# GpSimd waits for a sum before each gather, in a graph attention kernel

**Profiler page.** How to read it: one execution, slowest core, us unless ns; L and a number is a source line. 1 busy time by engine, 2 the same in 40 slices (tenths; PEclk the granted TensorE clock), 3 DMA queues, 4 the chain that set the end, 5 groups by cost and what they waited for, 6 DMA issues and landing times.

```text
span 7463.3 us, 134395 instructions
## 1 busy us (share of the span) xinstructions
PE 5337.5 (72%) x43507; PEld 3908.6 (52%) x43507; DVE 3548.7 (48%) x8385; ACT 1350.5 (18%) x4274; POOL 3471.2 (47%) x3708
## 2 busy tenths in 40 slices
PE   2577777777757777777775777777777477777775
PEld 0355555555435555555552555555555355555554
DVE  4255545555635455555464455454555433333335
ACT  0221111121211111111112111111111111111111
POOL 2444444444554444444445444444444555555552
PEclk9788888888878888888887888888888555655555
DMA  1223232323222233222222222222322122222221
GB/s 34 78 80 86 81 82 80 83 79 81 63 76 80 80 82 82 80 81 82 81 63 74 76 78 81 78 81 78 83 82 78 42 60 57 58 56 57 57 57 41
DMA packets 255131, 538.77 MB, mean 72 GB/s; under 512 B 76622, under 2 KB 107556, under 8 KB 254466
## 3 DMA queue, kind: packets, MB, share of 16 engines
q0 software_dynamic: 146880, 389.63, 19.7%
q1 hardware_dynamic: 107618, 140.55, 6.4%
HBM read 516.78 MB, written 13.98 MB: 71 GB/s over the span
## 4 chain that ended last, share of the span: by engine, by line
PE 58%; another core or an unknown queue 18%; issue 12%; DVE 9%; DVEq 1%; POOL 1%; DMA 0%; ACT 0%; SPq 0%; POOLq 0%; ACTq 0%
PE ps_o L812 24%; PE ps_z L764 14%; PE ps_z L758 10%; PE ps_s L778 6%; DVE acc L1161 3%; DVE weighted L1144 2%; PE ps_o L861 1%; PE ps_m L792 1%; DVE oh L1134 1%; PE ps_s L782 1%; PE ps_s L861 0%; DVEq L1161 0%; PE ps_m L861 0%; PE ps_z L849 0%
## 5 line engine op out<-in xcount | busy, mean ns | idle before, releaser
L540 POOL DMA_INDIRECT ring<-table,src_e x3328 | 3170.6, 953 | 3527.0 <-DVE weighted L1144 2355.4
L812 PE MATMUL ps_o<-weighted,oh 128*128 128x264 f32 (+1 forms) x6656 | 2421.6, 454 | 1221.0 <-DVE acc L1161 610.7
L1161 DVE TENSOR_TENSOR acc<-acc,ps_o 128x264 f32 (+1 forms) x3328 | 1248.3, 375 | 3223.2 <-remote 1733.5
L764 PE MATMUL ps_z<-oht,xr_parts 128*128 128x128 bf16 x17472 | 1919.7, 241 | 319.2 <-issue 316.4
L812 PEld LDWEIGHTS ps_o<-weighted,oh 128*128 128x128 f32 x6656 | 1270.2, 237 | 1437.2 <-issue 1107.9
L764 PEld LDWEIGHTS ps_z<-oht,xr_parts 128*128 x17472 | 1531.5, 110 | 499.6 <-issue 366.9
L636 ACT ACTIVATE relu_z<-ps_z 128x512 f32<-128x512 f32 x1456 | 866.1, 596 | 5096.2 <-remote 2968.4
L758 PE MATMUL ps_z<-ident,ring 128*128 128x128 f32 x5824 | 1431.8, 317 | 191.6 <-issue 129.6
L758 PEld LDWEIGHTS ps_z<-ident,ring 128*128 128x128 f32 x5824 | 883.0, 166 | 685.7 <-issue 473.6
L1144 DVE TENSOR_TENSOR weighted<-ring,ps_p 128x1024 f32<-128x1024 f32 (+1 forms) x784 | 794.3, 1013 | 0.0
L778 PE MATMUL ps_s<-relu_z,att_cols 128*32 128x128 f32 x11648 | 597.7, 326 | 138.2 <-ACT relu_z L636 126.9
(11 more groups left out here) (229 smaller groups left out, 2345.0 us busy)
## 6 DMA issues: line engine op xcount, KB each, us to landing
locbc<-loc_rows SPq DMA_DIRECT2D x417, 256.0 KB
ring<-table,src_e POOLq DMA_INDIRECT x3328
ring<-table SPq DMA_DIRECT2D x3, 3250.0 KB, 13.3
table<-ring SPq DMA_DIRECT2D x36, 260.0 KB, 2.3
ring<-table SPq DMA_DIRECT2D x1, 1650.0 KB, 7.8
table<-ring SPq DMA_DIRECT2D x12, 132.0 KB, 2.0
acc<-in_x SPq DMA_DIRECT2D x2, 768.0 KB
ring<-key_rows SPq DMA_DIRECT2D x3, 416.0 KB
```

The lines of the kernel that those rows point to most:

```text
L540: pool.indirect_dma_start(rows(l, x2, t, 1)[:, 0, :], None, table[l][:, :], bass.IndirectOffsetOnAxis(ap=src_e[:, local(l, c, CT, t):local ...
L764: ins = pe.matmul(zk[q], xr_parts[:, r, bass.ds(blk, 1), q * P:(q + 1) * P].rearrange("p b f -> p (b f)"), oht[:, g // 2 % 2, (g % 2 * GT ...
L812: pe.matmul(ps_o[:, k % 2, 0:WS[l]], oh[:, g % 2, k, :], weighted[:, g % 2, k, 0:WS[l]], start=True, stop=True).then_inc(summed, 1)
L1161: dve.tensor_tensor(a, a, ps_o[:, t % 2, 0:WS[l]], ALU.add).then_inc(flushed, 1)
```

**Timings so far.**

- time, median of 3: 7486.15 us (7482.67 to 7493.32)
- profiled execution: 7465.07 us, span 7463.3 us
- TensorE matmul busy: 5337.5 us (72%)
- VectorE busy: 3548.7 us (48%)
- GpSimd busy: 3471.2 us (47%)
- ScalarE busy: 1350.5 us (18%)
- software DMA queue (the gathers): 389.63 MB, 19.7% of 16 engines
- instruction queues: 6.82 MB and 1.78 MB, 633 packets
- granted TensorE clock: 0.79 over the span

**Computes.**

```python
def _gatv2(x, src, dst, Wl, bl, Wr, br, att, bias):
    n = x.shape[0]
    h, c = att.shape
    xl = (x @ Wl + bl).reshape(n, h, c)
    xr = (x @ Wr + br).reshape(n, h, c)
    e = jax.nn.leaky_relu(xl[src] + xr[dst], 0.2)
    s = jnp.einsum('ehc,hc->eh', e, att)
    m = jax.ops.segment_max(s, dst, num_segments=n)
    a = jnp.exp(s - m[dst])
    alpha = a / jax.ops.segment_sum(a, dst, num_segments=n)[dst]
    out = jax.ops.segment_sum(alpha[:, :, None] * xl[src], dst, num_segments=n)
    return out.reshape(n, h * c) + bias
...
h = lrelu(_gatv2(x, ...l0))
h = lrelu(_gatv2(h, ...l1))
h = lrelu(_gatv2(h, ...l2))
h = lrelu(_gatv2(h, ...l3)) + x
```

**Patch.** Before the gather of tile t (of chunk c), GpSimd waits until `summed` has counted to the tile's own number less 65. The slot that the gather writes was held by the tile 64 before it. The wait on `prepared` per group stays.

```diff
 LAG = NG + 5
+PACE = 2 * CT + 1
...
                     pool.sem_inc(pool_go, 1)
                     for k in range(GT):
                         t = g * GT + k
+                        at_least(pool, summed, lin(c, CT, t - PACE))
                         pool.indirect_dma_start(rows(l, x2, t, 1)[:, 0, :], None, table[l][:, :],
                                                 bass.IndirectOffsetOnAxis(ap=src_e[:, local(l, c, CT, t):local(l, c, CT, t) + 1], axis=0)
                                                 ).then_inc(gathered[x2 * NG + g], 16)
```

**Outcome.** Faster: a run takes 17.9% less time than it did.

The changed kernel takes 6149.96 us (6147.04 to 6152.36) beside 7489.1 us for the kernel before on the same chip: ratio 0.8208, 95% interval 0.8197 to 0.8218. That is 17.9% less. The profiled execution took 6151.10 us, with a span of 6149.4 us; TensorE was granted 0.87 of full speed in place of 0.79.

What follows compares the result with a forecast made beforehand. TensorE was taken to set the pace in the wide layers, at 2.08 us per tile with holes. A tenth of a 15% bound, some 1.2% or 90 us, came off the old time, giving 7400 us, range 7190 to 7510 us.

Steps and rivals of the forecast that it cites:

- GpSimd is not the limit by itself: Wide layers: a gather holds GpSimd 0.95 us, the next follows 0.30 us later, so 1.25 us per tile.
- TensorE sets the pace but not smoothly: Wide layers: TensorE needs 2.08 us per tile, sums every 1.05 us while running, almost stops from 3004 to 3011.6 us.
- the hole may be made by the gathers that go on through it: TensorE's stop near 3004 us: if four gathers issued meanwhile cause it, holding back about two shortens it; otherwise nothing changes.
- TensorE starved of instructions while gathers fill the DMA engines: Suspected reason for TensorE's stop from 3004 to 3011.6 us, with 7.48 us on an unknown queue; stated as unproven.
- the wait costs little while TensorE runs: The added wait per gather: a group's last tile still has 10 tiles in hand, about 10.5 us.
- a bound of 15%: Most the change could save: two held gathers, up to 2 x 1.25 = 2.5 us of 17 us or so per hole.
- a tenth of that: Share of the bound counted on, some 1.2% or 90 us, since held gathers come later and can meet the next fetch.
- spread gathers could meet every fetch and held ones come late: Case for slower: 0.1 us more per group in 832 groups, about 7570 us; slower by over 0.2% had chance 0.22.

Runs made afterwards that it cites:

- the kernel with the long break: Kernel before, no wait for sums, plus a GpSimd multiply of a 128x256 array after each fourth gather: 6072.53 us, ratio 0.8073.
- the short break: Kernel before, no wait for sums, plus a GpSimd multiply on only 128x2 elements after each fourth gather: 7167.5 us, ratio 0.938.

**Why the prediction was wrong.**

**The main cause.** GpSimd's indirect gathers, when they follow one another every 1.25 us, hold TensorE up. Its reports of finished work cease 1.9 us after the first gather of a run, and VectorE hears from it again about 2.3 us after the start of the last gather of a run of four, 2.8 us after that of a run of eight. TensorE gets over a run of four with about 1.0 us without a matmul; a run of eight leaves it without one for 6.2 us in the wide layers, nearly all from the fifth gather on. In the kernel before, a second group of four often followed the first at once: 1740 of 3328 gathers stood in runs of five or more (starts under 1.35 us apart). The changed kernel leaves 264 gathers in such runs, and its time is 0.8208 of the old (0.8197 to 0.8218). With no wait for sums at all, but 0.62 us of other work for GpSimd after each fourth gather, so that the next starts 2.40 us after the fourth, the ratio was 0.8073; with 0.20 us of such work and 1.99 us from start to start it was 0.938. It is the pause between runs that counts. With the same waits made four tiles weaker, so that they never hold a gather back, the ratio was 0.999.

**That GpSimd is not the limit by itself, and TensorE sets the pace but not smoothly: right.** The changed kernel takes 1.60 us per tile in the wide layers, still more than GpSimd's 1.25 us, and TensorE has 76% of the chain, up from 58%.

**That the hole may be made by the gathers that go on through it: right, where the prediction left it at an "if".** A pause after each fourth gather shrank the holes to about 1 us (0.8073), and waits that held nothing back left them as they were (0.999).

**That the hole looks like TensorE starved of instructions while gathers fill the DMA engines: wrong in both halves.** The 416 instruction fetches take a median of 0.99 us before and after, and TensorE's gaps do not follow the fetched blocks of 256 instructions. In the old kernel TensorE waited 610.7 us for VectorE to take an earlier sum, which VectorE can only do once TensorE has reported it; in the changed one it waited 83.3 us. And with a quarter of each row gathered, so that the gathers' queue moved 120.67 MB in place of 389.63 MB, the ratio was 1.0037: the holes stay as long. What holds TensorE goes with how the gathers follow one another and not with the bytes they move.

**That the wait costs little while TensorE runs, with 10 tiles in hand: right.** TensorE waited 56.3 us for gathers to land in the changed kernel and 56.1 us in the old one, and waits that held nothing back left the time at 0.999 of the old.

**The size, the step that failed.** The prediction let each hole of about 7.5 us shorten by at most 2 x 1.25 = 2.5 us for every 17 us or so, a bound of 15%, and then counted on a tenth of that, 90 us, because held gathers "can meet the next fetch". The fall was 1339 us, 17.9%. The tenth is what failed. The traces show no part of the fetch in the holes, and held gathers did not bring them back. Reckoned for two groups of four gathers, as the prediction did, TensorE's time without a matmul fell from 3.92 to 1.42 us in the wide layers (from 283.27 us per 578 tiles to 110.43 us per 624), so nearly the whole 2.5 us came. That the bound fits is luck: a run of eight loses not 2.5 us but about 4.2 us of idle when it is cut in two (6.2 less twice 1.0), and such runs started not every 17 us but every 50 us (24 in the 1200 us from 2400 us on), with shorter holes between them. The second term that failed is the clock, which the sum left out. It gave another 1.28 us per two groups, as TensorE's busy time fell from 12.69 to 11.40 us. In the stretch before, the granted clock is 0.50, that is 1.2 GHz, in the 4 us after a hole:

```profile
2992.00:2996.00 4.00, 4.00 (x49) 3.15 (x46) 1.46 (x3) 0.88 (x6) 3.01 (x4) 1.00 0.39 104
3005.00:3010.00 5.00, 0.82 (x6) 0.39 (x5) 0.00 (x0) 0.00 (x0) 3.23 (x4) 1.00 0.40 112
3012.00:3016.00 4.00, 4.00 (x29) 2.53 (x29) 3.98 (x16) 0.60 (x1) 0.00 (x0) 0.50 0.00 0
```

(The kernel before: window, its length, busy time of TensorE's matmuls and weight loads, VectorE, ScalarE and GpSimd, the granted clock, the DMA share.) TensorE does 49 matmuls in 4 us ahead of the hole and 29 in 4 us behind it. With the holes gone the wide layers run at 1.00 in place of 0.86, and TensorE's busy time falls by 410.2 us for the same matmuls. The Trainium skill, "TensorE: Matmul & The Clock Gate", Part 1, says that a gate passes half of the clock's pulses when the array has been little busy; by that rule the trace agrees, with 0.50 granted behind the hole and a sum's pair of matmuls at 1.22 us where it takes 0.66 us at full clock.

**That spread gathers could meet every fetch and held ones come late, for 7570 us: wrong.** A late start does cost, though. With one wait per group, for all the sums that its four gathers need, the ratio was 0.8993, since a group's first gather then starts 3.6 us after the fourth of the group before, and not 2.3; with only the earliest of the four waits it was 0.8554. So the first wait brings 14.5 of the 17.9 points, and to let each gather go as soon as its own sum is in brings the rest.

**What stays open.** Which part of a gather holds TensorE is not settled: the descriptors that GpSimd writes, the semaphore updates when they land, or something else of the issue. A kernel with as many gathers and fewer semaphore updates was not tried; with rows of a quarter the length the gathers took a quarter fewer packets (110,016 for 146,880) and the holes stayed. It is open as well whether TensorE stands still while its reports are late, or only the reports do until it runs out of work it may start. Nor is it settled why the kernel with the long break beats the change by 1.4 points, why the short break still saves 6.2%, or what exactly the three later waits add; that the late start, with one wait per group, puts gathers, hold and sums in a row is argued from a period of 7.4 us, not shown by a run of its own.

**What to carry to other kernels.**

Look at how an engine's instructions are bunched, not only at its share: GpSimd was busy for 47% of the span here, and its gathers still cost a sixth of the time. Where TensorE has holes that the profile puts down to an unknown queue, line them up with runs of indirect DMAs; if they begin some gathers into a run and end with it, cap the run at what costs little (four here, with 1.0 us of idle in place of 6.2 us for eight) and leave a pause that outlasts the hold (2.4 us from start to start here; 2.0 us was too short). And a hole costs TensorE twice (here 903.7 us without a matmul, and 410.2 us by the slower clock): its length, and the half clock behind it.

**What the runs showed of the hardware.**

- Indirect gathers of 128 rows, issued by GpSimd every 1.25 us, leave TensorE without matmuls from the fifth on. In a run of eight it is idle for 0.73, 1.07, 1.17 and 1.23 us of the slots of the fifth to the eighth, and goes on 3.4 us after the last gather's start. Rows of a quarter of the length change nothing of that (6.3 us of idle per run of eight, 6.1 with whole rows).
- TensorE's semaphore updates come late from the third gather of a run on, in runs of four too: scores recorded as ended at 3001.9 us were reported at 3007.96, a sum of 3003.1 us at 3010.84. Two sums recorded 1.05 us apart were then reported 0.13 us apart.
- The eight gathers are not slowed: the last packet of each is done about 2.4 us after its start, wherever it stands in the run.
- The Trainium skill, "DMA: Bandwidth & Descriptors", section "SWDGE vs HWDGE vs iDMA", says that the descriptor rings of such DMAs lie in SBUF and that GpSimd writes them. Whether that has to do with the hold, no run here shows.
